# Moving three of sixteen drive products per unit to GpSimd, reworking the turn formula, and giving ScalarE three more squares

**Profiler page.** How to read it: one execution, slowest core, us unless ns; L and a number is a source line. 1 busy time by engine, 2 the same in 40 slices (tenths; PEclk the granted TensorE clock), 3 DMA queues, 4 the chain that set the end, 5 groups by cost and what they waited for, 6 DMA issues and landing times. The chain is left out here.

```text
span 392.5 us, 3833 instructions
## 1 busy us (share of the span) xinstructions
PE 312.3 (80%) x955; PEld 89.3 (23%) x956; DVE 360.6 (92%) x487; ACT 305.3 (78%) x406; POOL 213.6 (54%) x173
## 2 busy tenths in 40 slices
PE   0869649777998999989788689759697787888874
PEld 0423223222322322212212112112121121313221
DVE  2999999999995998999999999999999999799854
ACT  2399996799889758797896895997983979788550
POOL 6000000004411177778888778679689799789520
PEclk9998958968998999999999999887998899999999
DMA  8300000000008328556165274183183174100000
GB/s 282 115 2 0 0 1 0 0 2 0 1 0 171 83 67 183 127 113 169 46 143 139 49 157 125 42 177 104 42 193 96 35 146 141 36 13 0 13 14 14
DMA packets 16501, 29.81 MB, mean 76 GB/s; under 512 B 3232, under 2 KB 3232, under 8 KB 16224
## 3 DMA queue, kind: packets, MB, share of 16 engines
q1 hardware_dynamic: 16480, 29.58, 31.0%
HBM read 3.88 MB, written 0.52 MB: 11 GB/s over the span
## 5 line engine op out<-in xcount | busy, mean ns | idle before, releaser
L955 DVE TENSOR_TENSOR_SCAN turn<-bank,turn 128x512 f32<-128x512 f32 x128 | 154.5, 1209 | 4.9 <-ACT bank L1186 4.9
L1186 ACT ACTIVATE bank<-xd,neg_A 128x512 f32<-128x512 f32 x112 | 75.0, 684 | 27.5 <-DVE turn L955 27.1
L1294 POOL TENSOR_TENSOR env<-turn,env 128x512 f32<-128x512 f32 x63 | 79.4, 1273 | 12.0 <-DVE turn L955 7.6
L747 PE MATMUL bank<-env,amps 128*64 128x512 f32 x128 | 61.4, 633 | 5.6 <-DVE amps L870 5.6
L941 DVE TENSOR_TENSOR turn<-bank,amps 128x512 f32<-128x512 f32 x96 | 63.5, 663 | 0.4 <-PE bank L715 0.3
L1253 POOL TENSOR_TENSOR xn<-hot,first_split 64x512 f32<-64x512 f32 x4 | 10.2, 2562 | 91.2 <-ACT first_split L1082 91.2
L1294 POOL TENSOR_TENSOR turn<-turn,amps 128x512 f32<-128x512 f32 x32 | 40.6, 1271 | 34.5 <-DVE turn L955 30.9
L1046 ACT ACTIVATE env<-xd,neg_half 128x512 f32<-128x512 f32 x64 | 40.7, 712 | 7.3 <-DVE xd L980 3.7
L1294 POOL TENSOR_TENSOR turn<-turn,env 128x512 f32<-128x512 f32 x32 | 40.6, 1271 | 10.2 <-DVE turn L955 5.5
L965 DVE TENSOR_TENSOR env<-env,turn 128x2048 f32<-128x2048 f32 x16 | 36.1, 2284 | 4.8 <-ACT turn L1054 4.8
L609 PE MATMUL bank<-env,w_sb 128*128 128x512 f32 (+1 forms) x50 | 27.9, 667 | 14.7 <-ACT env L1092 7.7
(11 more groups left out here) (189 smaller groups left out, 452.1 us busy)
## 6 DMA issues: line engine op xcount, KB each, us to landing
env<-hid SPq DMA_DIRECT2D x96, 64.0 KB, 2.0
xd<-turn SPq DMA_DIRECT2D x24, 256.0 KB, 4.7
amps<-turn SPq DMA_DIRECT2D x24, 256.0 KB, 4.7
amps<-hid SPq DMA_DIRECT2D x32, 64.0 KB, 2.7
first_rest<-turn SPq DMA_DIRECT2D x8, 256.0 KB, 4.7
ids_sb<-ids SPq DMA_DIRECT2D x1, 1024.0 KB, 7.8
pos_sb<-pos SPq DMA_DIRECT2D x1, 1024.0 KB, 12.3
xd<-first_rest SPq DMA_DIRECT2D x4, 256.0 KB, 4.8
```

The costliest lines, as they stand in the source:

```text
L747: last = mm(field_ps[b % 2][0:D, :], amps[:, j, s, :], env[:, j % RE, s, :], start=t == 0 and s == 0, stop=t == ST - 1 and s == SCALES - 1)
L955: v_.tensor_tensor_scan(state[c % RS], decay[c % RD][:, :], drive[c % RC], 0.0, ALU.mult, ALU.add).then_inc(s_state, 1)
L1186: act(decay[c % RD][:, :], dt_rep[k % RP], ACT.Exp, scale=neg_A[:, v // BATCH, p:p + 1]).then_inc(s_decay, 1)
L1294: tt(hc[c % RH], state[c % RS], c_rep[k % RW], ALU.mult).then_inc(s_hc, 1)
```

**Timings so far.**

| what | us |
|---|---|
| median of three runs (lowest to highest) | 395.53 (394.35 to 396.29) |
| the profiled execution: its own time | 395.71 |
| its span in the profile | 392.5 |
| VectorE busy | 360.6 (92% of the span) |
| TensorE matmuls busy | 312.3 (80%) |
| ScalarE busy | 305.3 (78%) |
| GpSimd busy | 213.6 (54%) |
| first and last scan start | 134.0 and 366.8 |

**Computes.**

```python
center = byte_pos[None, :] + lp[..., 0] * 0.05
xd = continuous_positions[:, None, :] - center[..., None]
for s in range(4):
    width = abs_w * multiscale_widths[s] + 1e-05
    z = xd / width[..., None]
    basis = exp(-0.5 * z * z) * cos(phase[..., None] + 2 * pi * z)
    basis_total += basis * (amp_scale[..., None] * scale_weights[s] ** 2)
...
def step(h, t):                      # over the 512 places
    xt, dtt, Bt, Ct = t
    dA = exp(dtt[..., None] * A)     # "decay"
    h = h * dA + dtt[..., None] * Bt[:, :, None, :] * xt[..., None]   # the last product is the "drive"
    y = einsum('bhpn,bhn->bhp', h, Ct)                                 # "read-out"
    return h, y
```

**Patch.** Three things change. In units 1 to 7 the drives of steps 12, 13 and 14 are made by GpSimd, at slots 2, 5 and 8 of the same unit; for that TensorE repeats the last quarter of B once more into a shared PSUM bank at slot 10 of the unit before, and ScalarE copies it to SBUF at slot 12. The turns are computed from the position itself, with a place per token and scale as the value subtracted, where the distance was the input before; one small product and one small difference are added to the parameters. ScalarE squares the distances of six tiles (three before), so that VectorE makes no distance for six tiles and no square for three more, and in VectorE's order one more tile is prepared before the amplitudes.

```diff
-SQUARES = 3
+SQUARES = 6
...
+POOLED = 3
+POOL_AT = (2, 5, 8)
...
+        if v + 1 < UNITS:
+            steps(v + 1, v, 10, (0, "pool_B"), (2, "pool_B_out"))
+        if v >= 1:
+            steps(v, v, 0, *((POOL_AT[g], f"pool_drive{g}") for g in range(POOLED)))
...
+def on_pool(c):
+
+    v, p = divmod(c, P_DIM)
+    m, g = divmod(p, G)
+    return v >= 1 and m == M - 1 and g < POOLED
+
+
+DVE_DRIVES = [c for c in range(UNITS * P_DIM) if not on_pool(c)]
+
+
+def drives_until(c):
+
+    return sum(d <= c for d in DVE_DRIVES)
+
...
     run("exp_table", 0) + run("square", 0) + run("envelope", 0) + run("square", 1) + run("envelope", 1)
-    + run("square", 2) + run("envelope", 2) + run("amp_exponent", 0)
-    + run("hidden1", 0, 1, 2, 3) + run("wave", 0, 1, 2) + run("hidden2", 0, 1, 2, 3)
-    + run("exp_table", 1) + run("envelope", 3, 4) + run("logit_rows", 0) + run("envelope", 5) + run("context", 0)
-    + run("wave", 3, 4, 5)
-    + run("exp_table", 2) + run("envelope", 6, 7, 8) + run("wave", 6, 7, 8) + run("field_out", 0)
-    + run("exp_table", 3) + run("envelope", 9) + run("slot", 1) + run("envelope", 10) + run("slot", 3) + run("envelope", 11)
-    + run("wave", 9, 10, 11) + run("slot", 7, 10, 11) + run("field_out", 1)
-    + run("envelope", 12, 13) + run("slot", 12) + run("envelope", 14) + run("slot", 14) + run("envelope", 15)
-    + run("wave", 12, 13, 14, 15) + run("field_out", 2))
+    + run("square", 2, 3) + run("envelope", 2) + run("amp_exponent", 0) + run("hidden1", 0, 1, 2, 3)
+    + run("wave", 0, 1, 2) + run("hidden2", 0, 1, 2, 3) + run("exp_table", 1) + run("square", 4)
+    + run("envelope", 3) + run("square", 5) + run("envelope", 4) + run("logit_rows", 0) + run("envelope", 5)
+    + run("context", 0) + run("wave", 3, 4, 5) + run("exp_table", 2) + run("envelope", 6, 7, 8)
+    + run("wave", 6, 7, 8) + run("field_out", 0) + run("exp_table", 3) + run("envelope", 9) + run("slot", 1)
+    + run("envelope", 10) + run("slot", 3) + run("envelope", 11) + run("wave", 9, 10, 11) + run("slot", 7, 10, 11)
+    + run("field_out", 1) + run("envelope", 12, 13) + run("slot", 12) + run("envelope", 14) + run("slot", 14)
+    + run("envelope", 15) + run("wave", 12, 13, 14, 15) + run("field_out", 2))
 
 DVE_ORDER = (
     run("prepare", 0, 1) + run("constants", 0) + run("prepare", 2, 3, 4, 5) + run("multiply", 0, 1, 2)
-    + run("prepare", 6) + run("amplitudes", 0)
-    + [job for j in range(7, TILES) for job in (("multiply", j - 4), ("prepare", j))]
-    + run("multiply", 12, 13, 14, 15))
+    + run("prepare", 6, 7) + run("amplitudes", 0)
+    + [job for j in range(8, TILES) for job in (("multiply", j - 5), ("prepare", j))]
+    + run("multiply", 11, 12, 13, 14, 15))
 
...
+                elif name == "pool_B":
+                    evacuated(pe, "B", v)
+                    fill("pB", v, 128, [(sel[:, M - 1, :], Bt[:, v % 2, :])])
...
-            v_.tensor_scalar(phase[:, :], phase[:, :], TURN, 0.25 * TURN, ALU.mult, ALU.add)
+            v_.tensor_scalar(phase[:, :], phase[:, :], 0.25, None, ALU.add)
...
-            link(v_.tensor_scalar(turn_w[:, :, :], inv_w[:, :, :], TURN, None, ALU.mult))
+            v_.tensor_scalar(turn_w[:, :, :], inv_w[:, :, :], TURN, None, ALU.mult)
+            link(v_.tensor_tensor(turn_at[:, :, :], over_scales(phase[:, :]), width[:, :, :], ALU.mult))
+            link(v_.tensor_tensor(turn_at[:, :, :], over_scales(center[:, :]), turn_at[:, :, :], ALU.subtract))
...
-                k = G * v + g
+                if on_pool(c):
+                    return
+                k, n = G * v + g, drives_until(c) - 1
                 if c == 0:
                     ve.wait_ge(s_wave, TILES)
-                if g == 0:
+                if g == 0 or on_pool(c - 1):
                     ve.wait_ge(s_brep, M * v + m + 1)
                 if m == 0:
                     ve.wait_ge(s_dxrep[k % RQ], 16 * (k // RQ + 1))
-                if c >= RC:
-                    ve.wait_ge(s_state, c - RC + 1)
-                v_.tensor_tensor(drive[c % RC], b_rep[(M * v + m) % 2][:, :], dx_rep[k % RQ], ALU.mult).then_inc(s_drive, 1)
+                if n >= RC:
+                    ve.wait_ge(s_state, DVE_DRIVES[n - RC] + 1)
+                v_.tensor_tensor(drive[n % RC], b_rep[(M * v + m) % 2][:, :], dx_rep[k % RQ], ALU.mult).then_inc(s_drive, 1)
...
+                v, g = c // P_DIM, c % G
                 ve.wait_ge(s_decay, c + 1)
-                ve.wait_ge(s_drive, c + 1)
+                if on_pool(c):
+                    ve.wait_ge(s_pool_drive, POOLED * (v - 1) + g + 1)
+                    driven = pool_drive[:, g, :]
+                else:
+                    ve.wait_ge(s_drive, drives_until(c))
+                    driven = drive[(drives_until(c) - 1) % RC]
                 if c >= RS:
                     ve.wait_ge(s_hc, c - RS + 1)
-                v_.tensor_tensor_scan(state[c % RS], decay[c % RD][:, :], drive[c % RC], 0.0,
+                v_.tensor_tensor_scan(state[c % RS], decay[c % RD][:, :], driven, 0.0,
                                       ALU.mult, ALU.add).then_inc(s_state, 1)
...
-                distance(j)
-                ve.wait_ge(s_xd, j + 1)
+                if j >= SQUARES:
+                    distance(j)
                 for s in range(SCALES):
-                    last = v_.tensor_scalar(fixed[:, s, :], xd[:, j % RD2, :], turn_w[:, j, s:s + 1], phase[:, j:j + 1],
-                                            ALU.mult, ALU.add)
+                    last = v_.tensor_scalar(fixed[:, s, :], pos_sb[:, j // ST, :], turn_at[:, j, s:s + 1], turn_w[:, j, s:s + 1],
+                                            ALU.subtract, ALU.mult)
                 last.then_inc(s_turned, 1)
                 if j >= SQUARES:
+                    ve.wait_ge(s_xd, j - SQUARES + 1)
                     if j >= RX:
                         ve.wait_ge(s_env, j - RX + 1)
                     v_.tensor_tensor(xd2[:, j % RX, :], xd[:, j % RD2, :], xd[:, j % RD2, :], ALU.mult).then_inc(s_squared, 1)
...
+                if j >= RX:
+                    ac.wait_ge(s_env, j - RX + 1)
                 act(xd2[:, j % RX, :], pos_sb[:, j // ST, :], ACT.Square, bias=neg_center[:, j:j + 1]).then_inc(s_square, 1)
...
-                        ac.wait_ge(s_drive, P_DIM * (v - 1))
+                        ac.wait_ge(s_brep, M * (v - 1))
+                        evacuated(ac, "pB", max(v - 2, 1))
                     act(Bt[:, v % 2, :], ps[:, :], ACT.Identity, bias=w128c(D_ + "_xp_bB")).then_inc(ev, 1)
+                elif name == "pool_B_out":
+                    if v >= 2:
+                        ac.wait_ge(s_pool_drive, POOLED * (v - 1))
+                    ps, ev = read("pB", v)
+                    act(pool_B, ps[:, :], ACT.Copy).then_inc(ev, 1)
...
-                        po.wait_ge(s_drive, P_DIM * (v - 1))
+                        po.wait_ge(s_drive, drives_until(P_DIM * (v - 2) + G - 1))
...
+                elif name[:-1] == "pool_drive":
+                    g = int(name[-1])
+                    k = G * v + g
+                    evacuated(po, "pB", v)
+                    po.wait_ge(s_dxrep[k % RQ], 16 * (k // RQ + 1))
+                    if v >= 2:
+                        po.wait_ge(s_state, P_DIM * (v - 1) + (M - 1) * G + g + 1)
+                    tt(pool_drive[:, g, :], pool_B, dx_rep[k % RQ], ALU.mult).then_inc(s_pool_drive, 1)
```

More of the change, by code:

```diff
@@ L207 @@
                 "x_proj_B": ["B"],
-                "x_proj_C": ["C"], "out_proj": ["o"], "ln2_var": ["v2"], "ln3_center": ["m3"], "ln3_var": ["v3"],
+                "x_proj_C": ["C"], "pool_B": ["pB"], "out_proj": ["o"], "ln2_var": ["v2"], "ln3_center": ["m3"], "ln3_var": ["v3"],
                 "conv": ["cv"], "ffn_route": ["w"], "ffn_col": ["wc"], "ffn_rank_sum": ["rank"],
@@ L293, in build @@
         turn_w = sb("turn_w", [128, TILES, SCALES])
+        turn_at = sb("turn_at", [128, TILES, SCALES])
         turns = sb("turns", [128, TILES])
@@ L384, in build @@
         s_drive = sem("s_drive")
+        s_pool_drive = sem("s_pool_drive")
         s_state = sem("s_state")
@@ L401, in build @@
         loc_rows = loc[:, :, :].rearrange("p j e -> p (j e)")
+        pool_drive, pool_B = cut(RT - 1), cut(RT + RE - 2)[:, 3, :]
         hot_f = hot[:, :, :].rearrange("p b t -> p (b t)").bitcast(F32)
@@ L505, in spread_dtx @@
                     before, h = divmod(k - RQ, G)
-                    sp_.wait_ge(s_drive, P_DIM * before + (M - 1) * G + h + 1)
+                    last = P_DIM * before + (M - 1) * G + h
+                    sp_.wait_ge(s_drive, drives_until(last))
+                    if on_pool(last):
+                        sp_.wait_ge(s_pool_drive, POOLED * (before - 1) + h + 1)
                 part = dtx_of(v)[32 * g:32 * g + 32, :]
@@ L713, in spread_B @@
                 if k >= 2:
-                    pe.wait_ge(s_drive, G * (k - 1))
+                    pe.wait_ge(s_drive, drives_until(G * (k - 1) - 1))
```

**Estimate beforehand.** VectorE was taken to bound both stages. From 395.5 us, 7 us for the scan stage and 3 us for the token stage were subtracted, giving 385.5 us, range 380 to 391.

**Outcome.** Run time went down by 2.7%.

The changed kernel takes 385.24 us (median of four runs, 384.23 to 387.24), the kernel before 395.91 us (median of four runs that now include one more, 394.35 to 398.24). The ratio is 0.973, with a 95% interval of 0.967 to 0.980: faster by 10.7 us. The profiled execution took 384.74 us, its span is 383.0 us (392.5 before).

A forecast was written before the change was run, and what follows sets the result against it.

The forecast's parts named there:

- The scan stage: Units 1 to 7: moving 21 drives from VectorE to GpSimd saves 7 us, after 1 us off for late read-outs.
- The step that a drive is worth 0.58 us on VectorE's path: Scans of units 1 to 7: each drive moved off VectorE frees 0.58 us, up to 12.2 us for 21.
- The step that GpSimd's load decides how much is kept: Units 1 to 7: three drives cost GpSimd 3.8 us; they fit at 210 to 240 us, not at 300 to 330.
- the count: Units with moved drives: full 1.7 us for about four, 1 us for one or two, nothing for the others: 8 us.
- The 1 us set aside for read-outs late at the gate: Scan stage, at the gate: read-outs that arrive late take 1 us off the 8 us gain.
- The step that found room on ScalarE: Scan stage: the extra repeat of B and its copy fall into gaps of TensorE and ScalarE; no size given.
- The token stage: Before the scans: VectorE sheds six distances and three squares, some 5 us; ScalarE pays for three squares; net 3 us.
- The slower case: Every unit: GpSimd falls behind, holding VectorE back 2.5 us per unit; no token gain; 401 us; slower has chance 0.04.

**Why the prediction was right.**

The total was right: 385.5 us forecast, 385.24 measured, well inside 380 to 391. Its mechanism held: VectorE bounds both stages and got less to do. But two of its terms were off in opposite directions, so that it came within 0.3 us is luck.

**The main cause.** VectorE, the engine that both stages wait for, lost 15 us of work (360.6 to 345.6 us busy). The gain has two parts of about the same size that add up within the noise. With the new token stage alone the kernel took 391.39 us against 396.49 (5.1 us less), with the moved drives alone 391.82 us against 396.49 (4.7 us less); the whole change is worth 10.7 us. The profiled executions before and after differ by 7.6 us from the first square on; where the other executions of before lose the rest, and how much of it is TensorE's clock, is not shown.

**The scan stage was over-sized: 7 us forecast, 4.7 measured** (3.3 to 7.4 by the interval; the seven units of its trace saved 4.6). The step that a drive is worth 0.58 us on VectorE's path held: units 2 and 5 became shorter by 1.73 and 1.67 us, and unit 3 by 2.69, of which 0.81 us is a wait for TensorE at half clock in the trace before. The step that GpSimd's load decides how much is kept held in direction: it is busy 25.57 of 26 us even in a unit that keeps everything, and the last units keep nothing. What failed is the count, the full gain in four units, something in one or two and nothing in the rest. Units 4, 6 and 7 did not end at zero but lost 0.48, 0.35 and 1.42 us, and unit 1 kept 0.58. The 1 us set aside for read-outs late at the gate did not show: VectorE's gates waited 2.9 us in all before and 2.2 after. With the drives left on VectorE in units 4, 6 and 7 the kernel was no slower than with all 21 moved (0.964 against 0.973 of the time before): moving those nine brought nothing.

**The step that found room on ScalarE failed in units 0, 1, 4 and 6.** I had put the extra repeat of B and its copy, which the moved drives need, into gaps of TensorE and ScalarE and looked no further at ScalarE. With less to do, VectorE asks for its decays (the factors that each scan takes from ScalarE) sooner, and they come late. In unit 1 it waits 0.91 us for them where it had not waited, most of the 1.16 us that this unit misses; 0.33 of it, and 0.71 us in unit 0, stand behind a ScalarE that waits longer for TensorE after the extra repeat. In unit 4 it waits 1.89 us, behind a GELU of 2.00 us with its table loads, and once more 1.07 us, where it had waited 0.81 us in all. In unit 4 ScalarE is not the only holder: without the GELU's work, unit 4 fell from 29.45 to 28.60 us only, ScalarE then waiting 3.35 us for GpSimd; with less work on GpSimd alone it stayed at 29.46; with both it fell to 26.38. In unit 7 it is GpSimd: with its residual additions cut to 16 columns the unit fell from 28.08 to 26.17 us.

**The token stage was under-sized: 3 us forecast, 5.1 measured.** The interval of the measured part is 4.0 to 8.3 us. To the first scan the 3 us are right (116.4 to 113.1 us from the first square). I stopped there. The stage ends on TensorE, which sums the field until well into unit 0, and on that path the new token stage is worth 3.9 us: the last sum ended 119.9 us after the first square with it and 123.8 us in the run with only the drives moved, which has the old token stage. There TensorE had waited over 2.5 us for a normalization on GpSimd that took 3.3 us beside VectorE's last tile; with the new stage that takes 1.26 us. In the trace before, the sum ended 1.65 us later still, because four matmuls ran at half clock after the same wait; that is no effect of the change. What makes up the rest of the 5.1 us is not shown.

**The slower case** needed GpSimd to hold VectorE back by more than it saves in every unit. Units 4, 6 and 7 did become longer, by 0.4 to 1.4 us, unit 4 by ScalarE as well, and the others did not.

**What to carry to other kernels.**

Before moving work off the busiest engine, add it to the receiver's load unit by unit, and move it only in the units where the receiver has room: 12 moved drives did as much here as 21. Then ask of every other engine that feeds the relieved one whether it can deliver at the new pace; two engines that are nearly full can hide behind each other, so that in one unit relieving either alone showed little (28.60 or 29.46 us, of 29.45) and both together much (26.38 us). And follow a stage to the engine that finishes it last, even where that is after the next stage has begun.

**What was not expected of the hardware.**

VectorE's last read-out, a product of two SBUF tiles, took 1.38 us before and 3.40 after. In both traces it ends 0.5 to 0.6 us after GpSimd's last read-out. Before, VectorE's and GpSimd's timelines:

```profile
366.43 2.49 POOL L1294 TENSOR_TENSOR env<-turn,env 128x512 f32<-128x512 f32 x2
368.08 1.38 DVE L948 TENSOR_TENSOR env<-turn,env 128x512 f32<-128x512 f32 x1
```

After:

```profile
355.24 3.40 DVE L981 TENSOR_TENSOR env<-turn,env 128x512 f32<-128x512 f32 x1
355.60 2.48 POOL L1350 TENSOR_TENSOR env<-turn,env 128x512 f32<-128x512 f32 x2
```

Before, GpSimd ended at 368.92 and VectorE at 369.46 us; after, at 358.08 and 358.64. With the drives alone it went the other way: VectorE's product took 0.93 us and GpSimd's two took 2.94 instead of 2.48. The drives, which take one operand from PSUM, kept 663 ns beside a full GpSimd. The Trainium skill's page "SBUF — State Buffer", section "Who interferes with whom", says that a VectorE instruction with two SBUF inputs contends with a GpSimd instruction that reads SBUF, and one with at most one SBUF input, outside VectorE's two-port modes, does not; the traces agree, 3.40 against 0.66 us. In the kernel after, the VectorE instruction was not through until two GpSimd instructions in a row were.

In one place of unit 6 TensorE's clock went with how long it had idled just before. In the run with the token stage alone, unit 6 took 34.99 us against 32.47 before; TensorE's timeline and a stretch of that run:

```profile
307.93 1.13 PE L609 MATMUL bank<-env,w_sb 128*128 128x512 f32 x2 [1.72 <-ACT turn L1107]
310.02 1.82 PE L609 MATMUL bank<-xn,w_sb 128*128 128x512 f32 x2 [0.96 <-ACT hid L1113]
```

```profile
310.20:313.60 3.40, 3.40 (x12) 0.60 (x13) 3.40 (x5) 3.17 (x6) 3.31 (x3) 0.51 0.89 208
```

After idling 1.72 and 0.96 us it was granted 0.51 of full speed, its lower level of 1.2 GHz, and two matmuls took 1.82 us where the same two took 1.10 in the kernels before and after. The two runs with a relieved GpSimd show the same: idle for 1.72 and 0.97 us, then two matmuls of 2.05 and 2.04 us. In the other five traces TensorE idled 0.97 us at most just before these two matmuls and was granted 1.00 in them. Such a stretch is worth 2 to 3 us in this unit, so unit 6 of these three runs was not read as an effect on GpSimd or ScalarE.

What stands before it does not settle it everywhere: before the field's last sums TensorE idled 2.50 us in the trace before and 2.57 in the run with the drives alone, and was granted 0.50 in the one and 1.00 in the other. Between 250 and 300 us the granted clock was 0.88 and 0.86 in the two traces with all drives on VectorE, and 0.90 to 0.97 in the six with moved drives. Whether a part of the drives' gain comes by this way was not tested.
